# Row moments kept in the rows, table work in other slots, and the summands of the second attention taken in four column tiles

### What does this kernel compute?

```python
def gnn(x, adj, W, a):                 # block 0: one head; block 1: four heads of 32
    Wh = einsum('bnf,hfd->bhnd', x, W)
    ei = einsum('bhnd,hd->bhn', Wh, a1)      # the "summands"
    ej = einsum('bhnd,hd->bhn', Wh, a2)
    e = leaky_relu(ei[:, :, :, None] + ej[:, :, None, :])
    att = softmax(where(adj > 0, e, -9e15), axis=-1)
    return elu(einsum('bhij,bhjd->bhid', att, Wh))

x = x + gnn0(layernorm(x), adj);  x = x + moe0(layernorm(x))
x = x + gnn1(layernorm(x), adj);  x = x + moe1(layernorm(x))
# layernorm: (x - mean) / sqrt(var + 1e-5);  moe: top 2 of 8 by the gate's logits
```

### What does the change do?

Three things are changed in both attentions or in the second.

1. The moments (mean and variance) are written by VectorE straight into the rows of X, and no longer into small tiles `mv` that GpSimd copied into X. Adding the epsilon moves from GpSimd to VectorE; the power to -1/2 stays on GpSimd and works on X.
2. Slots: in both attentions the links of the expert choice, the placing and the weights stand at other places in VectorE's step; in the second, TensorE's logits go from the third quarter of the step to the fourth, and ScalarE's exponentials of the logits from the second quarter to the first.
3. Second attention: the summands are computed turned round. The stationary operand is now the 128x32 weight (the 8 columns four times over) and the moving one the normalised rows, with the four graphs in four column tiles, so that the result comes out as 128x128 with the parts on partitions. One copy by ScalarE, then GpSimd splits it with per-partition masks in four operations of 128x128. The transposition by TensorE and its copy by ScalarE go.

```diff
@@ GpSimd
-            def deviations(l, t, lo, hi):
-                var = mv[t % RQ][:, lo:hi, :, 1].rearrange("p n g -> p (n g)")
-                pool.wait_ge(moments, n)
-                pool.tensor_scalar(var, var, EPS, None, ALU.add).then_inc(eps_added, 1)
+            def deviations(l, t):
+                groups = of_step(l, t)
+                var = moment(groups, P + 1, P + 2)
                 pool.wait_ge(eps_added, n)
-                pool.tensor_tensor(var, var, neghalf[:, 0:(hi - lo) * QG], ALU.pow).then_inc(rstd, 1)
+                pool.tensor_tensor(var, var, neghalf[:, 0:len(groups), :], ALU.pow).then_inc(rstd, 1)
@@
             def split_sums(q):
+                s = sumsT[q % 2]
                 pool.wait_ge(sums_copied, q + 1)
-                wait(pool, partsT_done, q - 1)
-                n = 2 * HEADS[1]
-                left = sums[q % 2][:, :, :]
-                for k in range(3):
-                    part = parts[q % 2][:, :, k * n:(k + 1) * n]
-                    pool.tensor_copy(part, left).then_inc(split, 1)
-                    pool.wait_ge(split, q * SPLIT_LINKS + 2 * k + 1)
-                    if k < 2:
-                        pool.tensor_tensor(rest[k][:, :, :], left, part, ALU.subtract).then_inc(split, 1)
-                        pool.wait_ge(split, q * SPLIT_LINKS + 2 * k + 2)
-                        left = rest[k][:, :, :]
+                pool.tensor_scalar(high[:, :], s[:, :], not_first[:, :], None, ALU.mult).then_inc(split, 1)
+                pool.wait_ge(split, q * SPLIT_LINKS + 1)
+                pool.tensor_tensor(low[:, :], s[:, :], high[:, :], ALU.subtract).then_inc(split, 1)
+                pool.wait_ge(split, q * SPLIT_LINKS + 2)
+                pool.tensor_scalar(middle[:, :], low[:, :], third[:, :], None, ALU.mult).then_inc(split, 1)
+                pool.wait_ge(split, q * SPLIT_LINKS + 3)
+                if q > 1:
+                    pool.wait_ge(s_done, NQ + (q - 1) * QG)
+                pool.tensor_tensor(partsT[q % 2][:, :], low[:, :], middle[:, :], ALU.subtract).then_inc(split, 1)
@@ the loop over steps
-                    if second:
-                        q = t - 5 - l
-                        pool.tensor_copy(X[:, QG * q:QG * q + QG, P:P + 2],
-                                         mv[t % RQ][:, 1, :, :]).then_inc(moments_kept, 1)
@@ TensorE
                     for g in range(QG):
-                        mm = pe.matmul(T_[:, g * 2 * H:(g + 1) * 2 * H], xnT[(j - 1) % 2][:, g * P:(g + 1) * P],
-                                       wa[:, :], start=True, stop=True)
+                        mm = pe.matmul(T_[g * n:(g + 1) * n, 0:P], wa[:, :], xnT[(j - 1) % 2][:, g * P:(g + 1) * P],
+                                       start=True, stop=True)
-                def turn_parts(t, j):
-                    pe.wait_ge(split, (t - 1) * SPLIT_LINKS)
-                    pe.transpose(T_[:, 3 * P:4 * P].bitcast(BF16)[:, 0:P], parts[j % 2][:, :, :].rearrange(
-                        "p g c -> p (g c)"), identb[:, :]).then_inc(partsT_done, 1)
@@ scores
-                        pe.wait_ge(partsT_copied, q + 1)
+                        pe.wait_ge(split, (q + 1) * SPLIT_LINKS)
@@ step, second attention
                                 summands(t, j)
-                                turn_parts(t, j)
-                                logits(t)
                             else:
                                 scores(t, j, u)
+                                logits(t)
@@ ScalarE
-                        act.activation(sums[(j - 1) % 2][:, :, :].rearrange("p g c -> p (g c)"), T_[:, 0:QG * 2 * H],
-                                       ACT.Copy).then_inc(sums_copied, 1)
-                def copy_partsT(t, j):
-                        act.activation(partsT[j % 2][:, :], T_[:, 3 * P:4 * P].bitcast(BF16)[:, 0:P],
-                                       ACT.Copy).then_inc(partsT_copied, 1)
+                        act.activation(sumsT[(j - 1) % 2][:, :], T_[:, 0:P], ACT.Copy).then_inc(sums_copied, 1)
@@
                             if u == 0:
                                 copy_x2T(t)
+                                exp_logits(t)
                             elif u == 1:
                                 copy_xT(t, j)
-                                exp_logits(t)
@@ VectorE
-                            ins = dve.bn_aggr(mv[t % RQ][:, i, g, :], st[t % RQ][:, i, g, :])
+                            ins = dve.bn_aggr(graph(q, g, P, P + 2), st[t % RQ][:, 0 if q > t else 1, g, :])
+                def add_eps(t):
+                    var = moment(groups, P + 1, P + 2)
+                    dve.wait_ge(moments, n)
+                    dve.tensor_scalar(var, var, EPS, None, ALU.add).then_inc(eps_added, 1)
@@ step, first attention
                         invert_sums(t, j)
+                        maxima(t, j, 0)
                         take_logits(t)
-                        maxima(t, j, 0)
+                        weigh(t, j)
                         first(t, 0)
-                        weigh(t, j)
+                        negated_leaky_max(t, j, 0)
+                        place(t, 0)
+                        row_stats(t, 1)
                         first(t, 1)
-                        negated_leaky_max(t, j, 0)
+                        place(t, 1)
+                        row_stats(t, 0)
                         first(t, 2)
...
                         row_moments(t)
+                        first(t, 3)
+                        add_eps(t)
+                        first(t, 4)
```

More of the change, by code:

```diff
@@ L104, in two @@
             return [sb(f"{name}{k}", shape, dt) for k in range(2)]
-        mv = [sb(f"mv{k}", [P, 2, QG, 2]) for k in range(RQ)]
         st = [sb(f"st{k}", [P, 2, QG, 6]) for k in range(RQ)]
-        neghalf = sb("neghalf", [P, 2 * QG])
+        neghalf = sb("neghalf", [P, 2, QG])
         minus_one = sb("minus_one", [P, 1])
@@ L113, in build_program @@
         hsb = [sb(f"hsb{k}", [P, QG * P]) for k in range(4)]
-        sums = two("sums", [P, QG, 2 * HEADS[1]])
-        rest = [sb(f"rest{k}", [P, QG, 2 * HEADS[1]]) for k in range(2)]
-        parts = two("parts", [P, QG, P // QG], BF16)
+        sumsT = two("sumsT", [P, P])
+        high = sb("high", [P, P], BF16)
+        low = sb("low", [P, P])
+        middle = sb("middle", [P, P], BF16)
         partsT = two("partsT", [P, P], BF16)
+        not_first, third = sb("not_first", [P, 1]), sb("third", [P, 1])
         pick_i = sb("pick_i", [P, QG, HEADS[1], P], BF16)
@@ L263, in xcols, with moment, of_step @@
             return X[:, bass.ds(q * QG, QG), lo:hi]
+        def moment(groups, lo, hi):
+            first, last = groups[0], groups[-1]
+            rows = X[:, QG * first:QG * last + QG, lo:hi].rearrange("p (q g) m -> p q g m", g=QG)
+            return rows[:, ::max(last - first, 1), :, :].rearrange("p q g m -> p q (g m)")
+        def of_step(l, t):
+            return [q for q in (t - 5 - l, t + 1) if 0 <= q < NQ]
         def graph(q, g, lo, hi):
@@ L369, in _ @@
             pool.memset(le[:, :, 0:1], 1.0)
-            pool.memset(neghalf[:, :], -0.5)
+            pool.memset(neghalf[:, :, :], -0.5)
             pool.memset(minus_one[:, :], -1.0)
             pool.memset(pc[:, :], 0.0)
-            for k in range(2):
-                pool.memset(parts[k][:, :, :], 0.0)
             pool.iota(tile_no[:, :], [[P, 2]], base=0, channel_multiplier=1, allow_small_or_imprecise_dtypes=True)
@@ L727, in _ @@
                 act.activation(repeated[:, :], bank[2 + c][:, 0:P], ACT.Copy).then_inc(setup_act, 1)
-            act.activation(wa[:, :], bank[4][:, 0:2 * HEADS[1]], ACT.Copy).then_inc(setup_act, 1)
+            n = 2 * HEADS[1]
+            for k in range(P // QG // n):
+                act.activation(wa[:, k * n:(k + 1) * n], bank[4][:, 0:n], ACT.Copy).then_inc(setup_act, 1)
             for l in range(2):
@@ L740, in copy_sums @@
                         act.wait_ge(sums_done, t)
-                        act.activation(sums[(j - 1) % 2][:, :, :].rearrange("p g c -> p (g c)"), T_[:, 0:QG * 2 * H],
-                                       ACT.Copy).then_inc(sums_copied, 1)
-                def copy_partsT(t, j):
-                    if there(t, 2, NQ):
-                        act.wait_ge(partsT_done, t - 1)
-                        act.activation(partsT[j % 2][:, :], T_[:, 3 * P:4 * P].bitcast(BF16)[:, 0:P],
-                                       ACT.Copy).then_inc(partsT_copied, 1)
+                        wait(act, split, (t - 2) * SPLIT_LINKS)
+                        act.activation(sumsT[(j - 1) % 2][:, :], T_[:, 0:P], ACT.Copy).then_inc(sums_copied, 1)
                 def copy_h(t, j):
@@ L908, in row_moments @@
                 def row_moments(t):
-                    lo, hi = 0 if there(t, -1, NQ) else 1, 2 if there(t, 5 + l, NQ) else 1
-                    if lo == hi:
+                    groups = of_step(l, t)
+                    if not groups:
                         return
```

(56 more changed lines are left out.)

67 lines of the change are left out of this document (29 added, 38 removed).

### What did one profiled run look like?

How to read it: one execution, slowest core, us unless ns; L and a number is a source line. 1 busy time by engine, 2 the same in 40 slices (tenths; PEclk the granted TensorE clock), 3 DMA queues, 4 the chain that set the end, 5 groups by cost and what they waited for, 6 DMA issues and landing times. The chain is left out here.

```text
span 1449.8 us, 38157 instructions
## 1 busy us (share of the span) xinstructions
PE 1270.0 (88%) x10450; PEld 1183.1 (82%) x10450; DVE 1211.1 (84%) x4768; ACT 1014.4 (70%) x3638; POOL 865.7 (60%) x1040
## 2 busy tenths in 40 slices
PE   5898888617999999969999999999984499999998
PEld 4787877517999999967888888988873499999997
DVE  2899989749999999955789899899885499999997
ACT  3877777405666666638989899899881266666665
POOL 2378887775555555553447777677656455555554
PEclk9999999758999999978999999889995699999999
DMA  7811111111222222247000000000000122222221
GB/s 193 174 36 34 35 35 33 37 49 39 72 69 68 68 74 67 63 112 205 1 7 19 24 22 20 22 24 16 24 24 30 48 66 65 73 70 70 67 70 35
DMA packets 114126, 82.08 MB, mean 57 GB/s; under 512 B 22952, under 2 KB 105404, under 8 KB 113921
## 3 DMA queue, kind: packets, MB, share of 16 engines
q1 hardware_dynamic: 95808, 45.38, 13.2%
q0 software_dynamic: 18112, 34.27, 7.1%
HBM read 43.44 MB, written 39.66 MB: 57 GB/s over the span
## 5 line engine op out<-in xcount | busy, mean ns | idle before, releaser
L853 ACT ACTIVATE hh<-bank,wst 128x128 f32<-128x128 f32 x1240 | 354.8, 369 | 184.2 <-PE bank L701 184.2
L701 PE MATMUL bank<-xsT,wst 128*128 128x128 f32 x2480 | 331.1, 277 | 0.0
L713 PE MATMUL bank<-experts,hh 128*128 x2480 | 329.1, 276 | 1.1 <-ACT hh L853 1.1
L452 POOL DMA_INDIRECT rows_by_pair<-X,idx_rows x256 | 257.1, 1004 | 97.3 <-issue 90.2
L701 PEld LDWEIGHTS bank<-xsT,wst 128*128 128x128 f32 x2480 | 304.7, 194 | 0.0
L713 PEld LDWEIGHTS bank<-experts,hh 128*128 128x128 f32 x2480 | 303.4, 193 | 1.5 <-issue 1.5
L769 ACT ACTIVATE ps<-es,negm 128x128 f32<-128x128 f32 x640 | 251.0, 414 | 18.0 <-DVE es L943 17.7
L474 POOL DMA_INDIRECT out_dram<-yo,xs x155 | 160.6, 1036 | 147.6 <-issue 84.3
L474 POOL DMA_INDIRECT between_blocks<-yo,xs x155 | 162.2, 1047 | 137.4 <-DVE yo L1248 72.6
L600 PE MATMUL bank<-hsb,pT 128*128 128x32 f32 (+1 forms) x1280 | 183.9, 291 | 0.8 <-ACT pT L779 0.8
L600 PEld LDWEIGHTS bank<-hsb,pT 128*128 128x128 f32 x1280 | 173.3, 210 | 2.1 <-issue 1.0
(11 more groups left out here) (147 smaller groups left out, 2417.1 us busy)
## 6 DMA issues: line engine op xcount, KB each, us to landing
xs<-rows_by_pair SPq DMA_DIRECT2D x310, 66.5 KB
X<-in_x_dram SPq DMA_DIRECT2D x32, 256.0 KB, 4.1
X<-between_blocks SPq DMA_DIRECT2D x32, 256.0 KB, 3.8
experts<-in_L_ffn_W_dram SPq DMA_DIRECT2D x32, 128.0 KB, 2.6
rows_by_pair<-X,idx_rows POOLq DMA_INDIRECT x256, 2.4
between_blocks<-yo,xs POOLq DMA_INDIRECT x155
out_dram<-yo,xs POOLq DMA_INDIRECT x155
rows_by_pair<-no_row SPq DMA_DIRECT2D x1, 1862.0 KB, 17.3
```

The source lines that it names most:

```text
L452: pool.indirect_dma_start(rows_dram, bass.IndirectOffsetOnAxis(ap=idx_rows[l][:, n:n + 1], axis=0), X[:, n, :], None).then_inc(scattered, 16)
L701: mm = pe.matmul(HH_[k][:, c * P:(c + 1) * P], wst[k][:, c // 2, (c % 2) * P:(c % 2 + 1) * P], xsT[k % 2][:, :], start=True, stop=True)
L713: mm = pe.matmul(y, hh[k % 2][:, 2 * e + c, :], w2_c.rearrange("p a d -> p (a d)"), start=(c == 0), stop=(c == 1))
L853: ins = act.activation(hh[k % 2][:, c, :], HH_[k][:, c * P:(c + 1) * P], func, bias=wst[k][:, c // 2, HID + c % 2:HID + c % 2 + 1])
```

### How fast was the old version?

| what | value |
|---|---|
| time, median of 3 runs | 1446.24 us (1445.3 to 1453.12) |
| the profiled execution's own time | 1451.59 us |
| span of the profiled execution | 1449.8 us |
| busy over the span: PE, DVE, ACT, POOL | 1270.0, 1211.1, 1014.4, 865.7 us |
| instructions: PE, DVE, ACT, POOL | 10450, 4768, 3638, 1040 |

### What happened to the run time?

The kernel now needs 0.94% less time.

The changed kernel takes 1437.84 us in the median, the kernel before 1450.83 us beside it: ratio 0.9906, 95% interval 0.9884 to 0.9929, so 13 us are gained, where 20 us were forecast.

A forecast was written before the change was run, and what follows sets the result against it. It took GpSimd, then VectorE, to bound the first attention, and TensorE and ScalarE to be near their bound in the second; 8 + 6 + 6 = 20 us gave 1426 us, range 1408 to 1444 us 8 times in 10.

The forecast's parts named there:

- the third term: Second attention: moved slots shorten VectorE's waits, winning back perhaps a quarter of ScalarE's 13.5 us idle in 19 steps, 6 us.
- GpSimd has no free microsecond there: First attention, from about 90 us: GpSimd is the fullest engine; 0.65 us less a step over some 25 steps could give 15 us.
- The halving of that term for VectorE as the next bound: First attention: VectorE, at over 91%, is the next bound and gets the epsilon, so half is counted, 8 us.
- GpSimd alone works at that end: First attention's drain, 290 to 340 us: GpSimd alone works on; no size of its own.
- The 0.15 us for VectorE's epsilon: First attention: VectorE takes over the epsilon at an estimated 0.15 us.
- The rival, that the slots made the first attention shorter: Stated with the old-slots run: maxima ahead of the wait for GpSimd's power; first mark returns to 320 to 322 us.
- The work lost by TensorE and ScalarE: Second attention: ScalarE loses a 274 ns copy a step, TensorE a transposition; 0.2 us over 32 steps, 6 us.
- GpSimd's four wider operations are paid for by what it loses: Second attention: GpSimd's four wider operations are about paid for by the work it loses; no gain or loss counted.
- the slower end: Both attentions: new waits, 0.4 us in each of some 70 steps, gains lost, about 1470 us; slower by over 0.5% 0.09.

### Why was the prediction right in direction and range, and wrong in one of its terms?

Forecast were 1426 us, 1408 to 1444 us, from three terms: 8 us in the first attention, 6 us in the second from work that TensorE and ScalarE lose, 6 us in the second from VectorE's moved slots. Measured were 1437.84 us, a gain of 13 us (ratio 0.9906). The direction and the range held; the third term had the wrong sign.

**The main cause of the gain is GpSimd's lighter step in the first attention.** Put forward was that GpSimd has no free microsecond there, since the gaps between its scatters (45.0 us over 119 scatters) hide behind a busy share of 80% (39.96 of 50 us). That was right. With the epsilon and the copy alone put back on GpSimd, the first fetch of the expert stage went from 313.4 to 322.7 us (321.8 us before the change) and the whole kernel to a ratio of 0.9986: nearly nothing is left of the gain. The change of the moments alone, in the kernel before, moved that fetch to 310.7 us. So the term is 9 to 11 us by this mark, for 8 us forecast. By the whole time only the removal shows it: the moments alone came to a ratio of 0.9976, with an interval from 0.9941 to 1.0012.

**The halving of that term for VectorE as the next bound was near, in part by luck.** The forecast took 0.65 us off GpSimd in each of 25 full steps and counted half. In the changed kernel the full steps became only 0.2 us shorter (22 of them went from 180.6 to 176.1 us, VectorE is busy 47.86 of 50 us, and GpSimd waits 17.1 us for it), but the end of the attention, which had no term of its own, became 5.3 us shorter (66.8 to 61.5 us). With the old slots put back the 22 steps took 171.0 us, 0.44 us less a step than before the change. That GpSimd alone works at that end was too strong: VectorE is busy 26.65 of 50 us in the same rows. The 0.65 us came from rows of the second attention; in the first the epsilon took 483 and the copy 204 ns, 0.69 us, so this changes little:

```profile
L398 POOL TENSOR_SCALAR mv<-mv 128x8 f32<-128x8 f32 x20 | 9.7, 483 | 0.6
L445 POOL COPY X<-mv 128x8 f32<-128x8 f32 x25 | 5.1, 204 | 1.6
```

The 0.15 us for VectorE's epsilon rested on no row; it took 0.27 us in the first attention.

**The rival, that the slots made the first attention shorter, fell.** VectorE had waited 16.0 us in 200 us for GpSimd's power, and the new order puts the maxima ahead of that wait. With GpSimd's old load in both, the first fetch comes at 321.8 us in the old order and at 322.7 us in the new, no difference; with the light load the old order is better by 3.7 us (309.7 and 313.4 us), and the wait is 1.2 us in both orders. The wait was a sign of GpSimd's load, and went with it.

**The work lost by TensorE and ScalarE was worth about what was counted, though the count missed the largest part.** With the old summands put back the second attention took 503.5 and not 497.6 us: 5.9 us for a forecast of 6 us. The forecast counted the transposition and the copy. What TensorE lost most of is the products themselves: their busy time in 360 us fell from 25.1 to 11.3 us, for 5.8 us of transpositions. That the number was met is therefore partly luck: with more work gone than counted, TensorE is busy 329.12 and not 343.72 us of 360, and the maxima of the scores done in that stretch stay at 106. With the old slots the second attention was 11.2 us shorter with the turned summands than without (489.6 and 500.8 us), but TensorE's granted clock differed too (0.93 and 0.86), so that the size there is not shown.

**The step that failed is: "the moved slots should shorten VectorE's waits ahead of them and win back perhaps a quarter, 6 us".** They cost 8.0 us there: with the old slots alone put back the second attention took 489.6 us for 497.6 us, and the whole kernel came to 1421.18 us, a ratio of 0.9811 to the kernel before. The forecast did not look at which waits stand at the new places. It took the time for which ScalarE idles because VectorE's maxima of the scores come late (13.5 us in 19 steps) and assumed that less of it would be left; it became 23.3 us. VectorE's own waits went from 39.4 to 45.4 us in 360 us: those for the ranks and for the elu's exponential shrank, but one for the gate's logits came, 17.7 us, and the one for the exponentials of the logits went from 8.3 to 22.1 us (with the old slots put back it is 17.1 us, so only 5 us of this rise belong to the slots).

**Which of the waits in the changed kernel costs was settled by moving each alone.** With the four VectorE instructions that compute the expert weights from those exponentials a quarter of a step later, the second attention took 482.5 us, 15.1 us less, the whole kernel came to a ratio of 0.9792, and ScalarE waited 11.5 and not 28.2 us for the maxima. With the logits taken later alone the second attention took 497.2 us, no change. With both it took 477.4 us, and the whole kernel came to 0.9795, no better than with the weights alone. In the changed kernel the sum of the exponentials stands directly ahead of maxima that ScalarE needs next; the kernel fixes VectorE's order, and in one step of the trace VectorE stood still for 1.95 us ahead of that sum, which is used much later, and ScalarE then waited 0.88 us for the maxima behind it.

**This wait is not by itself the difference between old and new slots.** With the old slots VectorE waited 17.1 us for the same exponentials and was still 8.0 us faster, so which part of the new order costs these 8.0 us stays open. Nor do the three parts add up one by one: put back alone in the changed kernel, load, summands and slots change the ratio by 0.0080, 0.0057 and -0.0095, together 0.0042, where the change as a whole gave 0.0094. The new slots cost 0.9 us in the first attention with GpSimd's old load and 2.7 us in the second with the old summands, both within what single traces differ by, and 3.7 and 8.0 us without them.

**The forecast that GpSimd's four wider operations are paid for by what it loses was off, without harm.** Its busy time rose from 235.97 to 249.98 us in 360 us of the second attention. It still waits 57.6 us there for VectorE's epsilon, and with its shorter old split put back the second attention was 5.9 us longer and not shorter. So the slower end, new waits of 0.4 us in some 70 steps, did not come; by its own terms (1446 and 28 us) it was 1474 and not 1470 us.

### What carries over to other kernels?

GpSimd, issuing the scatters of this kernel, was full at a busy share of 80%: add the gaps booked as issue before taking another engine for the bound. When work moves within an in-order step, ask of each moved instruction what it waits for and what stands right behind it; a wait for a value that is not needed soon belongs behind the instructions that others wait for, not ahead of them. And read what a relieved engine does with its time: TensorE was busy 4% less in the second attention here (329.12 for 343.72 us), and the same number of scores was done in that time.

### What did the hardware show that was not expected?

**Some of VectorE's small instructions are stretched while GpSimd works on large tiles.** From the timeline of the changed kernel in the second attention:

```profile
909.97 1.49 DVE L1012 TENSOR_TENSOR oh<-eq,c 128x64 f32<-128x64 f32 x1
910.17 1.19 POOL L423 TENSOR_TENSOR X<-X,mn 128x512 f32<-128x512 f32 x1
```

The 128x64 comparison ends with GpSimd's addition of 128x512; its mean in the second attention is 1281 ns, for 228 ns in the first, where GpSimd has no such addition. In the kernel before the same instruction took 212 ns in the second attention, but the 128x4 `negm` took 440 ns there for 181 ns in the changed kernel: the slots moved another instruction beside the addition. Both instructions have two inputs in SBUF (`negm` the same tile twice). The Trainium skill, GPSIMD Engine Reference, section Specifications, says that GpSimd shares its SBUF interfaces with VectorE, with contention for VectorE's instructions that have two SBUF inputs; the trace agrees (1281 ns beside the addition, 228 ns without it), and no run here isolated it.

**Four column tiles take less than half the time of the old products.** The four summand products of a step kept TensorE busy 25.1 us in 360 us in the old form and 11.3 us in the new one (209 and 208 records), with 128 columns moving for 8. The Trainium skill, TensorE: Matmul & The Clock Gate, Part 3, says that products in different column tiles run concurrently. The shorter busy time agrees with that, but the weights are smaller as well (128x32 for 128x128, their loads 4.1 us for 25.3 us), and no run here tells the two apart.

**TensorE's granted clock differed between kernels that do nearly the same work.** Over 700 to 1060 us its mean was 0.86 of 2.4 GHz in the kernel with the moments alone, where TensorE was busy 358.49 us of 360, and 0.96 and 0.97 where it was busy 329.12 us (the changed kernel) and 331.68 us (the changed kernel with the old summands). A mean below 1.00 has stretches at the lower level of 1.2 GHz in it. Each figure is of one execution. TensorE had the fewest gaps where its clock was lowest; a lower clock also makes its instructions longer, and why it was granted was not tried.
